# Graph convolution: the node's own term as float32 products on 32x64 tiles, with neighbours innermost

### What does this kernel compute?

```python
x_j = jax.vmap(lambda n, i: n[i])(nodes, idx)
x_i = nodes[:, :, None, :]
feat = jnp.concatenate([jnp.broadcast_to(x_i, x_j.shape), x_j - x_i], axis=-1)
h = jnp.einsum('bnkc,oc->bnko', feat, ew) + eb
h = h * es + et
h = jax.nn.gelu(h, approximate=False)
h = jnp.max(h, axis=2)
```

### Which lines change?

The projection makes the neighbour term alone (192 columns). The node term is a float32 product of the node features with the weights, eight products on tiles of 32 rows by 64 columns, each node repeated eight times, written ahead of the gather into the same banks. The outputs in PSUM lie with the neighbour innermost, so the one-hots, which VectorE writes as before with the node innermost, are read by TensorE with a step of 64 elements, and VectorE's maximum reads contiguous elements. Two of the four windows of a group pair swap halves (h ^ u), which reaches into self_term, fc2 and the loads and stores; the node's own values are kept in the order of the windows.

```diff
-        pb = sb("pb", [128, 2, 3, G, 2 * O], BF)
-        gel = sb("gel", [GR, 2, G, NB, NN])
+        pb = sb("pb", [128, 2, 3, G, O], BF)
+        gel = sb("gel", [GR, 2, G, NN, NB])
...
-                nc.scalar.copy(pb[:, k, part, :, :].rearrange("p g o -> p (g o)"), bank[:, 3, 0:2 * G * O]
+                nc.scalar.copy(pb[:, k, part, :, :].rearrange("p g o -> p (g o)"), bank[:, 3, 0:G * O]
...
-                nc.vector.tensor_reduce(top[:, k, :, :], gel[:, k, :, :, :].rearrange("p x k i -> p x i k"),
-                                        axis=mybir.AxisListType.X, op=ALU.max).then_inc(s["tree_done"], 1)
+                nc.vector.tensor_reduce(top[:, k, :, :], gel[:, k, :, :, :], axis=mybir.AxisListType.X, op=ALU.max
+                                        ).then_inc(s["tree_done"], 1)
...
-                here = og[:, b, 2 * a:2 * a + 2, :, wx, :]
-                last = nc.vector.tensor_tensor(here, here, top[:, k, 2 * a:2 * a + 2, :].rearrange(
-                    "p x (r c) -> p x r c", c=WS), ALU.max)
+                here = og[:, b, 2 * a:2 * a + 2, wx, :]
+                last = nc.vector.tensor_tensor(here, here, top[:, k, 2 * a:2 * a + 2, :], ALU.max)
...
-                mm(bank[:, 3, 0:2 * G * O], both, wp[:, :], start=True, stop=False, skip_group_check=True
+                mm(bank[:, 3, 0:G * O], both, wp[:, :], start=True, stop=False, skip_group_check=True
...
-                mm(bank[:, 3, 0:2 * G * O], nidentb[:, :], pb[:, k, part, :, :].rearrange("p g o -> p (g o)"),
+                mm(bank[:, 3, 0:G * O], nidentb[:, :], pb[:, k, part, :, :].rearrange("p g o -> p (g o)"),
...
+            def node_term(b, wx):
+
+                for a in range(2):
+                    for u in range(2):
+                        for h in range(2):
+                            g = 32 * (2 * a + (h ^ u))
+                            mm(bank[64 * h:64 * h + O, QB[2 * a + u], :].rearrange("p (i k) -> p i k", k=NB),
+                               wn[g:g + C + 1, :],
+                               yb[g:g + C + 1, b, wx, u, :].unsqueeze(2).broadcast_to([C + 1, NN, NB]),
+                               start=True, stop=False)
+
             def gather(n, k, a):
 
                 for part in range(3):
                     for u in range(2):
                         for h in range(2):
-                            mm(bank[64 * h:64 * h + O, QB[2 * a + u], :], pb[64 * u:64 * u + 64, k, part, 2 * a + h, O:2 * O],
-                               i2b[64 * u:64 * u + 64, :].unsqueeze(1).broadcast_to([NN, NB, NN]),
-                               start=part == 0, stop=False)
-                for part in range(3):
-                    for u in range(2):
-                        for h in range(2):
-                            last = mm(bank[64 * h:64 * h + O, QB[2 * a + u], :],
-                                      pb[64 * u:64 * u + 64, k, part, 2 * a + h, 0:O],
-                                      onehot[64 * u:64 * u + 64, k, 2 * a + h, :, :], start=False, stop=part == 2)
+                            g = 2 * a + (h ^ u)
+                            last = mm(bank[64 * h:64 * h + O, QB[2 * a + u], :].rearrange("p (i k) -> p i k", k=NB),
+                                      pb[64 * u:64 * u + 64, k, part, g, :],
+                                      onehot[64 * u:64 * u + 64, k, g, :, :].rearrange("p k i -> p i k"),
+                                      start=False, stop=part == 2)
                         if part == 2:
                             last.then_inc(s["gat_mm"], 1)
...
                 if ahead1:
+                    at_least(pe, s["gel_done"], G * (n + 1))
+                    node_term(r1 // WX, r1 % WX)
                     pe.wait_ge(s["lo_done"], n + 2)
                     pe.wait_ge(s["onehot_done"], n + 2)
-                    at_least(pe, s["gel_done"], G * (n + 1))
                 if ahead2:
                     project(n + 2, i + (wx + 2) // WX, r2 // WX, r2 % WX)
```

More of the change, by code:

```diff
@@ L43 @@
 for _name, _n in (("center", 128), ("mean4", G), ("norm4", G), ("ident", 128), ("prefix", 128),
-                  ("negi", NN), ("i2", NN),
+                  ("negi", NN),
                   ("w1", F), ("w2", 32), ("ls_row", 32), ("ln_g", 1), ("ln_b", 1), ("b1", 1), ("b2", 1), ("ls", 1),
@@ L47 @@
                   ("fc1", 128), ("s1", 1), ("b1f", 1), ("t1", 1),
-                  ("edge_a", G * 2 * O), ("edge_b", G * 2 * O), ("edge_t", G * 2 * O), ("es_row", O),
-                  ("self_a", 256), ("self_t", 256), ("es_self", 256),
+                  ("edge", G * O), ("node_a", O), ("node_b", O), ("node_t", O), ("es_row", O),
+                  ("self_a", 512), ("self_t", 512), ("es_self", 512),
                   ("fc2", 64), ("s2_row", 64), ("s2", 1), ("b2f", 1), ("t2", 1)):
@@ L111, in build @@
         c1 = sb("c1", [128, 1])
-        wp = sb("wp", [128, G * 2 * O])
-        ws = sb("ws", [128, 2, 128])
+        wp = sb("wp", [128, G * O])
+        wn = sb("wn", [128, O])
+        ws = sb("ws", [128, G, 128])
         f2 = sb("f2", [128, 64])
@@ L120, in build @@
         negb = sb("negb", [128, G, NN], BF)
-        i2b = sb("i2b", [128, NN], BF)
         x1t = ht[:, :, :].rearrange("p (b u) l -> p b u l", b=2)
@@ L140, in build @@
         onehot = sb("onehot", [128, 2, G, NB, NN], BF)
-        pb = sb("pb", [128, 2, 3, G, 2 * O], BF)
-        gel = sb("gel", [GR, 2, G, NB, NN])
+        pb = sb("pb", [128, 2, 3, G, O], BF)
+        gel = sb("gel", [GR, 2, G, NN, NB])
         top = sb("top", [GR, 2, G, NN])
-        og = sb("og", [GR, 2, G, SR, WX, WS])
+        og = sb("og", [GR, 2, G, WX, NN])
         bank = ctx.enter_context(nc.psum_tensor("bank", [128, 8, 512], F32))
@@ L274, in load_res @@
                         sp.dma_start(x1r[64 * u + C * h:64 * u + C * h + C, b, :, :],
-                                     x1_d[i, h:G:2, C * u:C * u + C, :].rearrange("a c l -> c a l")).then_inc(x1r_in[b], 16)
+                                     x1_d[i, (h ^ u):G:2, C * u:C * u + C, :].rearrange("a c l -> c a l")).then_inc(x1r_in[b], 16)
             def store_iter(i, b):
@@ L281, in store_iter @@
                     for h in range(2):
-                        dst = out[bass.ds(8 * q + (2 * h + u), 2, 4), :, bass.ts(st, SR), :]
+                        dst = out[bass.ds(8 * q + (2 * (h ^ u) + u), 2, 4), :, bass.ts(st, SR), :]
                         sp.dma_start(dst.rearrange("a c h w -> c a (h w)"), outs[64 * u + C * h:64 * u + C * h + C, b, :, :]
@@ L453, in self_gelu @@
                 act.wait_ge(s["self_mm"], G * i + (x + 1))
-                nc.scalar.activation(og[:, b, x, :, :, :].rearrange("p r w c -> p w r c"),
-                                     bank[0:GR, 7, 0:L].rearrange("p (w r c) -> p w r c", w=WX, c=WS), ACT.Gelu
+                nc.scalar.activation(og[:, b, x, :, :].rearrange("p w i -> p (w i)"), bank[0:GR, 7, 0:L], ACT.Gelu
                                      ).then_inc(s["selfg_done"], 1)
@@ L468, in edge_gelu @@
                     at_least(act, s["og_done"], n - 1)
-                nc.scalar.activation(gel[:, k, x, :, :].rearrange("p k i -> p (k i)"), bank[0:GR, QB[x], :], ACT.Gelu
+                nc.scalar.activation(gel[:, k, x, :, :].rearrange("p i k -> p (i k)"), bank[0:GR, QB[x], :], ACT.Gelu
                                      ).then_inc(s["gel_done"], 1)
@@ L605, in _ @@
             nc.vector.scalar_tensor_tensor(c1[:, :], P("b1f"), P("s1"), P("t1"), ALU.mult, ALU.add)
-            nc.vector.tensor_tensor(wp[:, :], P("edge_a"), P("edge_b"), ALU.subtract)
+            nc.vector.tensor_tensor(wn[:, :], P("node_a"), P("node_b"), ALU.subtract)
+            nc.vector.tensor_tensor(wp[:, :].rearrange("p (g o) -> p g o", o=O),
+                                    P("edge").rearrange("p (g o) -> p g o", o=O),
+                                    P("es_row").unsqueeze(1).broadcast_to([128, G, O]), ALU.mult)
             nc.vector.tensor_tensor(ws[:, :, :].rearrange("p a m -> p (a m)"), P("self_a"), P("es_self"), ALU.mult
@@ L610, in _ @@
             dve.wait_ge(edge_set, 1)
-            wpv = wp[:, :].rearrange("p (g o) -> p g o", o=O)
-            nc.vector.tensor_tensor(wpv, wpv, P("es_row").unsqueeze(1).broadcast_to([128, 2 * G, O]), ALU.mult)
+            nc.vector.tensor_tensor(wn[:, :], wn[:, :], P("es_row"), ALU.mult)
             nc.vector.tensor_tensor(ws[:, :, :].rearrange("p a m -> p (a m)"), ws[:, :, :].rearrange("p a m -> p (a m)"),
@@ L615, in _ @@
             dve.wait_ge(edge_set, 2)
-            nc.vector.tensor_tensor(wp[:, :], wp[:, :], P("edge_t"), ALU.add)
+            nc.vector.tensor_tensor(wn[:, :], wn[:, :], P("node_t"), ALU.add)
             nc.vector.tensor_tensor(f2[:, :], P("fc2"), P("s2_row"), ALU.mult)
@@ L622, in _ @@
             nc.vector.tensor_copy(prefb[:, :], P("prefix"))
-            nc.vector.tensor_copy(negb[:, :, :], P("negi").unsqueeze(1).broadcast_to([128, G, NN]))
-            nc.vector.tensor_copy(i2b[:, :], P("i2")).then_inc(ready, 1)
```

(33 more changed lines are left out.)

### Where does the old version spend its time?

One profiled execution on the slowest core, in us unless ns is written; L12 is line 12 of the kernel. 1 busy time (PEld: TensorE's weight loads), 2 busy tenths in 40 slices (PEclk: granted clock), 3 DMA queues, 4 the chain that ended last, 5 costly groups with the idle time before them and its releaser, 6 DMA issues.

```text
span 2034.3 us, 47799 instructions
## 1 busy us (share of the span) xinstructions
PE 1790.6 (88%) x16178; PEld 952.7 (47%) x16178; DVE 1537.0 (76%) x4999; ACT 1258.5 (62%) x2602; POOL 504.8 (25%) x158
## 2 busy tenths in 40 slices
PE   6997999998899989898989899898989898888996
PEld 2443555554445544444444455454545454444552
DVE  5222233332799989898989989898989898989998
ACT  0001566664677767676767677676767676767774
POOL 5001465653122222121211222222212122212220
PEclk9998799997999999999999999999999999999998
DMA  7884244442000000000000000000000000000000
GB/s 138 149 145 101 57 108 106 109 109 76 8 22 22 22 23 22 23 19 5 22 22 22 23 22 22 23 22 23 22 23 22 13 20 14 22 23 22 15 15 15
DMA packets 145177, 85.77 MB, mean 42 GB/s; under 512 B 115264, under 2 KB 142144, under 8 KB 144832
## 3 DMA queue, kind: packets, MB, share of 16 engines
q1 hardware_dynamic: 144960, 82.83, 17.9%
HBM read 53.89 MB, written 28.90 MB: 41 GB/s over the span
## 4 chain that ended last, share of the span: by engine, by line
PE 84%; ACT 7%; issue 5%; DVE 3%; DMA 1%; SPq 0%; POOL 0%; ACTq 0%; DVEq 0%; POOLq 0%
PE bank L998 13%; PE bank L1004 12%; PE bank L818 8%; PE bank L961 8%; PE bank L970 7%; PE bank L933 5%; PE bank L975 4%; PE bank L858 3%; PE bank L841 3%; ACT pb L461 3%; PE bank L866 3%; PE bank L850 3%; PE bank L907 3%; PE bank L925 3%; PE bank L945 2%
## 5 line engine op out<-in xcount | busy, mean ns | idle before, releaser
L727 DVE TENSOR_REDUCE top<-gel 112x256 f32<-112x2048 f32 x196 | 728.3, 3716 | 22.7 <-issue 21.1
L469 ACT ACTIVATE gel<-bank 112x512 f32<-112x512 f32 x784 | 446.3, 601 | 152.0 <-PE bank L1004 147.9
L998 PE MATMUL bank<-i2b,pb 64*48 64x512 bf16 x4704 | 335.9, 390 | 26.0 <-issue 25.4
L1004 PE MATMUL bank<-onehot,pb 64*48 64x512 bf16 x4704 | 335.1, 388 | 23.4 <-issue 23.4
L346 POOL TENSOR_TENSOR rn<-nv,mhalf 128x28 f32<-128x28 f32 x28 | 134.3, 4796 | 885.4 <-DVE hsq L688 885.4
L461 ACT CAST pb<-bank 128x384 bf16<-128x384 f32 x588 | 282.0, 480 | 41.7 <-PE bank L970 40.3
L352 POOL TENSOR_TENSOR xa<-rnt,yb 128x512 f32<-128x512 f32 (+1 forms) x56 | 180.1, 3218 | 282.0 <-ACT rnt L434 282.0
L335 POOL TENSOR_TENSOR rs<-ve,mhalf 112x16 f32<-112x16 f32 x56 | 162.5, 2901 | 284.0 <-DVE ve L634 284.0
L720 DVE TENSOR_SCALAR onehot<-slot 128x256 bf16<-128x256 bf16 x1568 | 228.8, 223 | 2.1 <-ACT slot L518 2.1
L737 DVE TENSOR_TENSOR og<-og,top 112x128 f32<-112x128 f32 x392 | 141.6, 362 | 105.9 <-PE bank L961 96.6
L998 PEld LDWEIGHTS bank<-i2b,pb 64*48 64x48 bf16 x4704 | 114.9, 101 | 225.8 <-issue 146.5
(11 more groups left out here) (88 smaller groups left out, 2186.7 us busy)
## 6 DMA issues: line engine op xcount, KB each, us to landing
xrows<-in_x SPq DMA_DIRECT2D x24, 392.0 KB
xrows<-conv_d SPq DMA_DIRECT2D x112, 84.0 KB
xt<-in_x SPq DMA_DIRECT2D x112, 84.0 KB
x_d<-x1o SPq DMA_DIRECT2D x112, 84.0 KB
ht<-x_d SPq DMA_DIRECT2D x112, 84.0 KB
xt<-x_d SPq DMA_DIRECT2D x112, 84.0 KB
out<-x1o SPq DMA_DIRECT2D x112, 84.0 KB
conv_d<-x1o SPq DMA_DIRECT2D x24, 196.0 KB
```

The lines of the kernel that those rows point to most:

```text
L469: nc.scalar.activation(gel[:, k, x, :, :].rearrange("p k i -> p (k i)"), bank[0:GR, QB[x], :], ACT.Gelu).then_inc(s["gel_done"], 1)
L727: nc.vector.tensor_reduce(top[:, k, :, :], gel[:, k, :, :, :].rearrange("p x k i -> p x i k"), axis=mybir.AxisListType.X, op=ALU.max).then ...
L998: mm(bank[64 * h:64 * h + O, QB[2 * a + u], :], pb[64 * u:64 * u + 64, k, part, 2 * a + h, O:2 * O], i2b[64 * u:64 * u + 64, :].unsqueeze( ...
L1004: last = mm(bank[64 * h:64 * h + O, QB[2 * a + u], :], pb[64 * u:64 * u + 64, k, part, 2 * a + h, 0:O], onehot[64 * u:64 * u + 64, k, 2 * ...
```

### What were the times without the change?

| | |
|---|---|
| median of 3 runs | 2039.79 us (2027.47 to 2053.43) |
| span of the profiled execution | 2034.3 us |
| TensorE busy | 1790.6 us (88%) |
| TensorE weight loads | 952.7 us (47%) |
| VectorE busy | 1537.0 us (76%) |
| ScalarE busy | 1258.5 us (62%) |
| GpSimd busy | 504.8 us (25%) |
| chain that ended last | TensorE 84%, ScalarE 7%, issue 5%, VectorE 3% |

### Faster or slower?

New time over old: 1.2916, so slower.

The changed kernel takes 2633.2 us (median; 2624.28 to 2637.6) against 2033.63 us before: a ratio of 1.2916, 95% interval 1.2832 to 1.3. It is slower by 600 us, 3.06 us for each of the 196 steps. An execution with a lower granted clock than the kernel's others takes longer, and the ratios leave such executions out.

A forecast was written before the change was run, and what follows sets the result against it. TensorE and VectorE were taken as nearly full, the waits almost wholly through TensorE. Terms summed to -0.3 us a step, about -0.45 with shorter splits and freed VectorE; over 196 steps -90 us, 1950 us, 8 in 10 between 1810 and 2260.

The forecast's parts named there:

- the size of the stepped read: TensorE's 24 gather products, reading one-hots with a step, grow 1.5 times, from 1.30 to 1.95 us a step, plus 0.65 us.
- The counter-case: Gather: two one-hot streams sharing 64 partitions slow each other to three times, 2.6 us more, near 2330 us; slower 0.33 overall.
- The maximum: VectorE's maximum, read contiguously, falls from 3.72 us to 2.2 to 2.5 us, freeing about 1.3 us a step.
- the eight float32 node products: Added on TensorE: eight float32 products of 512 columns, about 1.2 us a step if all eight overlap.
- the two subtractions: Both subtractions on TensorE halve, saving about 0.15 us a step.
- The projection: TensorE's projection falls from 384 to 192 columns: half of its 0.65 us, 0.32 us saved a step.
- what node products hide: Ahead of the wait for the last split, some 0.4 us of the node products fills lost TensorE time each step.
- Without a cost of stepping: If TensorE's stepped one-hot read cost nothing extra, the kernel would be near 1825 us.
- what VectorE's freedom is worth: Freed VectorE, near 5.7 us a step, together with shorter splits moves the sum from -0.3 to about -0.45 us a step.

### Why was the prediction wrong?

The prediction was 1950 us, faster at 0.55, between 1810 and 2260 us. The kernel takes 2633 us, 1.29 times the 2034 us before. The main cause is TensorE's read of the one-hots with a step of 64 elements: with that read alone put back to contiguous order, the kernel took 1934 us.

- **The step that failed: the size of the stepped read.** The prediction took a float32 product with alternating far elements, 1.5 times as long as its plain sister, and carried the ratio 1.5 over to the bfloat16 gather: 1.30 to 1.95 us a step. The trace shows 5.37 us. The read has a time of its own for each column, whatever the plain product takes: 5.37 us in six rounds of 512 columns is 1.75 ns a column, about the same at a granted clock of 1.00 and of 0.71, and with half of the streams. A contiguous bfloat16 column took 1.30 us / 6 / 512 = 0.42 ns before, so stepped columns take four times as long. The row in hand, read as a time for each column, would have warned: 1.12 us for two instructions of 448 columns is 1.25 ns a column. As an estimate, six rounds of 512 at that price are 3.8 us, 2.5 us more than before in place of 0.65, which alone turns the forecast to slower. The measured price is higher still; why the two patterns differ was not tried.

- **The counter-case had the right side and the wrong mechanism.** It said that the two one-hot streams that share 64 partitions slow each other to three times the time, 2330 us, which already lies outside the stated range. With one stream on each half of the partitions, 12 products took 5.25 us against 5.37 us for 24: the sharing isn't the cause. A step of 132 bytes in place of 128 left the gather at 5.42 us, so it isn't the power of two either. With two contiguous elements for each jump it took 3.04 us and the kernel 2135 us: the price goes nearly by the number of jumps.

- **Right: most single sizes of the other terms.** The maximum came to 2.28 us (2.2 to 2.5 forecast), the eight float32 node products overlap on their eight tiles, 1.03 us (1.2), and the two subtractions save 0.16 us (0.15). The projection was forecast to halve and didn't: it went from 0.65 to 0.52 us, a saving of 0.13 us in place of 0.32.

- **Too high: what node products hide.** Without a cost of stepping the forecast was 1825 us; with a contiguous read the kernel takes 1934 us. The prediction let the node products fill 0.4 us of lost time a step, by standing ahead of the wait for the last split. So much isn't there to fill: before the change TensorE's wait for the last split, ahead of the projection, came to 24.4 us in 55 waits over 1400 us (182 steps), 0.13 us a step. The waits view of the kernel before, 600 to 2000 us (us in total, times, longest us):

```profile
PEld bank L970 <- ACT pb L461: 24.4, 55, 0.6
```

  Without this term the sum from measured lines is -1.19 (gather with its node term, 2.60 to 1.41) + 1.03 - 0.13 - 0.16 = -0.45 us a step, 88 us in all, near the 100 to 115 us that the run with the contiguous read shows (1934.41 against 2033.63 us; ratio 0.9438).

- **Too high: what VectorE's freedom is worth.** The prediction itself said that VectorE alone would show little, then counted it in. With the node innermost throughout, the maximum strided as before (3.70 us) and the new node term and smaller projection kept, the kernel took 1950.66 us, 0.9556 of before (0.9465 to 0.9648). With the contiguous maximum and a contiguous read it took 0.9438 (0.9322 to 0.9554). The difference is about 1%, and the intervals overlap. So about 4% is gained by the node term and the projection, and the reordering paid about 700 us on TensorE for about 1% on VectorE.

Open: that a shorter gather uncovers a wait for ScalarE's split (35.4 us in all with the contiguous read, 2.0 us in the change) is read from traces, not tried by a run. Only steps of 64, 66 and 128 elements were read by TensorE, and contiguous runs of one, two and 512 elements; from which step or below which run the price sets in was not tried.

### What carries over to other kernels?

When an access pattern is turned, the jump is paid by whoever steps: VectorE's maximum (1.4 us a step), TensorE's read (4 us) or VectorE's one-hot write (3.6 us). Put it where the engine has slack, and price it in ns for each jump, not as a ratio taken from another data type: here a float32 product with far elements took 1.5 times its plain time, the bfloat16 gather four times. Before paying for an engine's relief, see from the chain of waits whether it sets the step at all: VectorE had 3% of the chain before the change.

### What was not expected of the hardware?

- TensorE's stepped read hardly depended on its clock and on its neighbours: 512 columns of bfloat16 took 0.88 us at a granted clock of 0.50 with two tiles at work, and 0.90 us at 1.00 with four.
- Leaving out half of the gather's products made the kernel slower, 3105 us against 2633: the gather kept its 5.25 us, the granted clock averaged 0.669 in place of 0.947, and the other products ran at 1.2 GHz for long stretches. One gather of twelve products and the stretch after it, in the windows view (stretch us, its length, busy us of each engine, granted clock, DMA):

```profile
546.00:551.25 5.25, 5.25 (x13) 0.60 (x13) 1.37 (x9) 2.40 (x5) 1.34 (x1) 1.00 0.01 2
551.45:554.92 3.47, 3.47 (x16) 2.43 (x14) 1.67 (x13) 2.42 (x6) 0.00 (x0) 0.51 0.00 0
```

  The gather began at the full clock, 2.4 GHz, and the products behind it ran at 1.2 GHz; this recurs through the trace. With all 24 products the clock stayed at 1.00 behind the gather that began at 1500.04 us. But it is a single execution, and the kernel before was also measured once at 2814 us and a granted clock of 0.609, so that the missing products lowered the clock is likely and not shown. The Trainium skill's page "TensorE: Matmul & The Clock Gate", section "Part 1: The HAM clock gate", has the clock set by how busy TensorE has been recently. By the profile TensorE was busy 95% of this run and 93% of the change, so its busy share doesn't tell the two apart.
- VectorE's bfloat16 one-hot writes cost 0.15 us for 256 contiguous elements (1.16 us for eight), 0.22 us with a step of 4 bytes (1.74 us for eight) and 0.59 us with a step of 16 bytes (4.73 us for eight).
